# Macaron block with two routed MoE layers: expert outputs stored to one row per token and rank, and summed behind the expert loop

**Trace summary.** The page is one execution under the profiler, slowest core; times in us unless marked ns, Lnnn a source line. Parts: engine busy times, 40 slices in busy tenths (PEclk is TensorE's granted clock), DMA queues, the critical chain, the costliest instruction groups (busy, mean ns, idle before and its releaser), DMA issues. The chain is left out here.

```text
span 2830.9 us, 53406 instructions
## 1 busy us (share of the span) xinstructions
PE 2366.3 (84%) x17192; PEld 2042.6 (72%) x17192; DVE 1889.3 (67%) x3680; ACT 1592.6 (56%) x3017; POOL 1304.2 (46%) x1188
## 2 busy tenths in 40 slices
PE   6975659765899995469999999999999773999994
PEld 5863448643899994348887888888788542999993
DVE  5544546463688885458886886788588562788884
ACT  4332224242688884137775775677577351788883
POOL 0000001067588886035553554455355066688784
PEclk9995579877899997679999999999999887999997
DMA  8444100022688885265000000000000022788885
GB/s 319 172 76 80 37 8 1 18 81 101 185 207 202 204 207 140 68 230 206 0 0 1 0 0 1 1 0 1 1 0 0 18 91 90 210 209 201 200 208 152
DMA packets 197043, 277.90 MB, mean 98 GB/s; under 512 B 51456, under 2 KB 137280, under 8 KB 196800
## 3 DMA queue, kind: packets, MB, share of 16 engines
q1 hardware_dynamic: 132416, 225.37, 26.0%
q0 software_dynamic: 64512, 50.96, 9.4%
HBM read 157.42 MB, written 143.79 MB: 106 GB/s over the span
## 5 line engine op out<-in xcount | busy, mean ns | idle before, releaser
L2119 DVE TENSOR_REDUCE att_bias<-low 128x1 f32<-128x1024 f32 x256 | 312.2, 1220 | 179.7 <-PE low L1905 179.7
L2046 ACT CAST att_turned_hi<-high 128x512 fp32r<-128x512 f32 x512 | 275.5, 590 | 253.4 <-PE high L1915 245.8
L1350 POOL DMA_INDIRECT moe_a_sum<-moe_a_e_y,moe_a_e_row x192 | 310.9, 1619 | 84.6 <-issue 61.3
L1350 POOL DMA_INDIRECT moe_b_sum<-moe_b_e_y,moe_b_e_row x192 | 304.1, 1584 | 91.2 <-issue 67.3
L2160 DVE TENSOR_TENSOR att_turned_lo<-high,att_turned_hi 128x512 fp32r<-128x512 f32 x512 | 327.1, 680 | 1.7 <-ACT att_turned_hi L2046 1.7
L2089 POOL TENSOR_TENSOR att_raw<-att_raw,att_cos 128x512 f32<-128x512 f32 x64 | 82.4, 1287 | 483.2 <-ACT att_raw L2021 483.2
L2025 ACT ACTIVATE att_probs<-low,att_bias 128x1024 f32<-128x1024 f32 x256 | 288.9, 1129 | 17.4 <-DVE att_bias L2119 17.4
L1915 PE MATMUL high<-ident,att_probs 128*128 128x128 f32 x2048 | 266.9, 273 | 0.1
L1915 PEld LDWEIGHTS high<-ident,att_probs 128*128 128x128 f32 x2048 | 237.3, 141 | 38.3 <-issue 1.6
L1926 PE MATMUL high<-att_turned_hi,mla_latent 128*128 128x512 f32 x512 | 217.3, 424 | 1.1 <-DVE att_turned_lo L2160 1.1
L1905 PE MATMUL low<-mla_keys_hi,att_query_hi 128*128 128x512 f32 x512 | 206.9, 404 | 10.0 <-POOL att_query_lo L2093 5.3
(11 more groups left out here) (442 smaller groups left out, 6838.4 us busy)
## 6 DMA issues: line engine op xcount, KB each, us to landing
slots_x<-zero SPq DMA_DIRECT2D x128, 390.0 KB, 5.3
moe_a_e_x<-slots_x SPq DMA_DIRECT2D x64, 390.0 KB, 4.3
moe_b_e_x<-slots_x SPq DMA_DIRECT2D x64, 390.0 KB, 4.8
moe_a_e_w<-in_l_gate_up SPq DMA_DIRECT2D x64, 368.0 KB
moe_b_e_w<-in_l_gate_up SPq DMA_DIRECT2D x64, 368.0 KB
moe_a_e_rows<-in_l_down SPq DMA_DIRECT2D x64, 128.0 KB
moe_b_e_rows<-in_l_down SPq DMA_DIRECT2D x64, 128.0 KB
moe_a_e_rows<-in_l_down SPq DMA_DIRECT2D x128, 48.0 KB
```

Of the source, the lines that this page charges most:

```text
L1350: pool.indirect_dma_start(out=core.sums[name][par], out_offset=bass.IndirectOffsetOnAxis(ap=row[par][:, j:j + 1], axis=0), in_=y[par][:, j ...
L2046: act.copy(turned_hi[par][:, 4 * q:4 * q + 4, j * P:(j + 1) * P], B[4 + q][:, :].rearrange("p (c k) -> p c k", k=P)).then_inc(hi_done[q], 1)
L2119: dve.tensor_reduce(bias[:, j % 2:j % 2 + 1], core.scores[j % 2][:, :], AX, ALU.max, negate=True).then_inc(bias_done, 1)
```

**Timings so far.**

| what | value |
|---|---|
| median of 3 runs | 2830.52 us (2827.97 to 2833.04) |
| profiled execution, its own time | 2832.66 us |
| its span in the profile | 2830.9 us |
| mean granted TensorE clock | 0.899 of full speed |
| PE / DVE / ACT / POOL busy, share of the span | 84% / 67% / 56% / 46% |
| accumulating stores of `moe_b`, first and last start | 2428.0 and 2801.4 us |
| accumulating stores of `moe_a`, first and last start | 737.6 and 1110.7 us |

**Reference program.**

```python
def _L1_ffn_ref(hidden_states, gate_w, w_gate, w_up, w_down, sh_gate, sh_up, sh_down):   # E=64, F=176, D=256
    scores = jax.nn.softmax(x @ gate_w.T, axis=-1)
    topk_w, topk_idx = jax.lax.top_k(scores, 6)
    topk_w = topk_w / (topk_w.sum(-1, keepdims=True) + 1e-20)
    flat_e = topk_idx.reshape(-1); flat_w = topk_w.reshape(-1)
    order = jnp.argsort(flat_e)
    se, st, sw = flat_e[order], order // 6, flat_w[order]
    pos = jnp.arange(A) - offsets[se]                 # place within the expert
    valid = pos < C                                   # C = 384 slots per expert
    buf = jnp.zeros((E, C, D), x.dtype).at[se, pos_c].add(jnp.where(valid[:, None], x[st], 0))
    g = jnp.einsum('ecd,efd->ecf', buf, w_gate)
    u = jnp.einsum('ecd,efd->ecf', buf, w_up)
    eo = jnp.einsum('ecf,edf->ecd', jax.nn.silu(g) * u, w_down)
    gathered = eo[se, pos_c] * (sw * valid.astype(sw.dtype))[:, None]
    y = jnp.zeros_like(x).at[st].add(gathered).reshape(B, S, D)
    return y + _shared_swiglu(hidden_states, sh_gate, sh_up, sh_down)
# in the whole: x = x + 0.5 * _L1_ffn_ref(_layernorm(x), ...)
```

**Change tried.** The two sum arrays per layer give way to one array `terms` with a row for each token and rank (12288 rows of 256 floats), shared by both layers. The row number that travels with a slot is now 6 x token + rank, and the store is a plain indirect DMA without an addition. Since a dropped assignment leaves its row unwritten, all of `terms` (12.6 MB) is cleared ahead of each layer: for `moe_a` in the second small MoE, for `moe_b` in the attention. The combine loads six rows per token, group by group into buffers of their own, and adds them to X in six additions per group instead of two. The conversion of the row numbers on ScalarE is as before.

```diff
-        self.sums = {n: [nc.dram_tensor(f"{n}_sum{i}", [TOKENS, D], F32).ap() for i in range(2)] for n in ("moe_a", "moe_b")}
+        self.terms = nc.dram_tensor("terms", [TOKENS * K1, D], F32).ap()
...
-CLEARED = 16 * (E1 + 2)
+CLEARED = 16 * (E1 + K1)
...
-    for s in core.sums[name]:
-        sp.dma_start(s.rearrange("(p t) d -> p t d", p=P), core.zero[:, 0:1, 0:D].to_broadcast([P, TILES, D])
-                     ).then_inc(core.cleared, 16)
+
+
+def clear_terms(core, sp):
+
+
+    view = core.terms.rearrange("(q p r) d -> q p r d", q=K1, p=P)
+    for q in range(K1):
+        sp.dma_start(view[q], core.zero[:, 0:1, 0:D].to_broadcast([P, TILES, D])).then_inc(core.cleared, 16)
...
-                clear_slots(core, sp, "moe_a")
+                clear_slots(core, sp)
+        else:
+            @block.sync
+            def _(sp):
+                clear_terms(core, sp)
...
-        token = sb("token", [P, TILES])
+        token = sb("token", [P, TILES, K1])
...
                 s.then(dve.tensor_copy(out_rows[g % 2][:, :, :, AT],
-                                       token[:, GT * g:GT * g + GT].unsqueeze(2).to_broadcast([P, GT, K1])))
+                                       token[:, GT * g:GT * g + GT, :]))
...
-                    pool.indirect_dma_start(out=core.sums[name][par],
+                    pool.indirect_dma_start(out=core.terms,
                                             out_offset=bass.IndirectOffsetOnAxis(ap=row[par][:, j:j + 1], axis=0),
-                                            in_=y[par][:, j, :], in_offset=None, bounds_check=TOKENS - 1,
-                                            oob_is_err=False, compute_op=ALU.add).then_inc(added[par], 16)
+                                            in_=y[par][:, j, :], in_offset=None, bounds_check=TOKENS * K1 - 1,
+                                            oob_is_err=False).then_inc(added[par], 16)
...
-        part = [sb(f"part{i}", [P, TILES, D]) for i in range(2)]
+        part = [sb(f"part{g}", [P, GT, K1, D]) for g in range(GROUPS)]
...
-        views = [s.rearrange("(t p) d -> p t d", p=P) for s in core.sums[name]]
+        view = core.terms.rearrange("(t p k) d -> p t k d", p=P, k=K1)
...
             for g in range(GROUPS):
-                for i in range(2):
-                    sp.dma_start(part[i][:, rows(g), :], views[i][:, rows(g), :]).then_inc(loaded[g], 16)
+                sp.dma_start(part[g][:, :, :, :], view[:, rows(g), :, :]).then_inc(loaded[g], 16)
...
-                    sp.wait_ge(summed, 2 * g + 2)
+                    sp.wait_ge(summed, K1 * g + K1)
...
-                dve.wait_ge(loaded[g], 32)
-                s = Steps(dve, summed, 2 * g)
-                for i in range(2):
-                    s.then(dve.tensor_tensor(X[:, rows(g), :], X[:, rows(g), :], part[i][:, rows(g), :], ALU.add))
+                dve.wait_ge(loaded[g], 16)
+                s = Steps(dve, summed, K1 * g)
+                for k in range(K1):
+                    s.then(dve.tensor_tensor(X[:, rows(g), :], X[:, rows(g), :], part[g][:, :, k, :], ALU.add))
...
-            clear_slots(core, sp, "moe_b")
+            clear_slots(core, sp)
+            clear_terms(core, sp)
```

More of the change, by code:

```diff
@@ L278, in _, with clear_slots @@
             dve.memset(core.eps[:, 1:2], RMS_EPS)
-CLEARED = 16 * (E1 + 2)
-def clear_slots(core, sp, name):
+CLEARED = 16 * (E1 + K1)
+def clear_slots(core, sp):
     view = core.slots_x.rearrange("(e p j) d -> e p (j d)", p=P, j=CT)
@@ L2281, in laid_out @@
     a["iota64"] = np.tile(np.arange(E1, dtype=np.float32), (P, 1))
-    a["token"] = np.arange(TOKENS, dtype=np.float32).reshape(TILES, P).T
+    a["token"] = np.arange(TOKENS * K1, dtype=np.float32).reshape(TILES, P, K1).transpose(1, 0, 2)
     a["earlier"] = np.triu(np.ones((P, P), np.float32), 1)
```

**Forecast.** Expert loops were taken as bound by TensorE with GpSimd close beside it, the combines as uncovered. Combine loads 2 x 19, plus 5 for additions, minus 24 from the loops, gave +19 us: 2850 us, range 2832 to 2870 us.

**Outcome.** New time over old: 1.007, so slower.

| what | before | after |
|---|---|---|
| median of 3 runs | 2830.52 us | 2853.84 us (2851.1 to 2854.7) |
| ratio, 95% interval | | 1.007 (1.0056 to 1.0083) |
| profiled execution, its own time | 2832.66 us | 2851.1 us |
| span | 2830.9 us | 2849.3 us |
| POOL busy / DVE busy in the span | 46% / 67% | 39% / 68% |

The kernel became slower by 0.7%. In the two traces the loops give back 10.1 us each and the combines cost 17.1 and 23.5 us more: -20.2 + 40.6 = +20.4 us. The profiled spans differ by 18.4 us. The rest is of the size of the scatter between executions.

What follows compares the result with a forecast made beforehand.

Steps and rivals of the forecast that it cites:

- GpSimd leaves the path and TensorE stands right behind it at 5.70 us per expert: Expert loops: plain stores need 3.9 us per expert, TensorE 5.70 us; 365 us against some 373 us, about 7 us per loop.
- The cost of a plain store: Expert loops: 990 ns per plain indirect store plus 0.30 us of issue, against 1.55 us plus 0.30 us accumulating.
- The loops give 12 us each: Two expert loops: about 7 us from pace, 4 us at the end, perhaps 1 us from landing; -24 us for both.
- The tail of 4 us: End of each loop: the drained backlog and three shorter issues give about 4 us more.
- the landing behind them: End of each loop: a faster landing of the last stores gives perhaps 1 us.
- Each combine costs 19 us more for the loads: Both combines: 12.6 MB at 392 GB/s takes about 33 us where the loads took about 14 us, +19 us each.
- Six additions behind the last group instead of two, +5 us: Last combine: six adds of 1.24 us instead of two for the last group, +5 us before the final store.
- The sum of 24 us for the last combine: Last combine: +19 us for its loads and +5 us for the last group's additions.
- Clearing 12.6 MB costs nothing, as the queue is idle there: Stages ahead of each MoE layer: clearing costs DMA time only where the queue is idle; nothing added to the sum.
- The strongest other side: Both loops: accumulating stores hold them up through two output buffers; 2 x 31 us back against 43, near 2812 us; faster 0.11.

**Why the prediction was right, and which of its steps were off.**

The change replaces two accumulated sums by six stored terms per token. The kernel went from 2830.52 to 2853.84 us, a ratio of 1.007 (1.0056 to 1.0083); forecast were 2850 us. The main cause of the loss is the combine behind each loop: it now loads 12.6 MB instead of 4.2 MB and makes 24 additions instead of 8 while no other work covers them. The two combines grew from 46.9 to 64.0 us and from 20.6 to 44.1 us, 40.6 us together, and the loops gave back 10 us each. With the plain store alone in the kernel before, so without the wider combine, it ran in 0.9931 (0.9915 to 0.9948) of the time, both loops 10 us shorter. With the accumulating store alone put back into the changed kernel, it stood at 1.0149 (1.0132 to 1.0166), both loops at 383 us. The two measured halves, -0.7% and +1.5%, add up to about the whole.

1. *GpSimd leaves the path and TensorE stands right behind it at 5.70 us per expert, which gives back 7 us per loop.* The two engines were named rightly, and the sum came out, but how the time was lost was not as told, so the size is in part luck. The 5.70 us are a single step, taken while TensorE made up for a wait with steps of 5.61 us. In both kernels the usual step is 5.76 us, in 49 of 63 steps of the last loop before and 59 after, and TensorE is busy 100.00 of 100 us in such a stretch of either. At 5.76 us the same working would have given 373 - 64 x 5.76 = 4 us.

   What the kernel before lost, it lost at three places per loop. Every 57th store GpSimd fell behind, by about 1.8 us at the first place of the last loop, and made none of it good. There it held up the landing of its stores, ScalarE (2.19 us) and TensorE (1.79 us, with the clock granted at 0.50 for the 3 us behind it). The three places cost 6.4 us in the last loop. With plain stores GpSimd waits 1.72 us for nearly every expert. That wait took up its one stop of 1.33 us, and no other engine waited.

   GpSimd needed 5.80 us per expert before, not 5.55 us. The cost of a plain store was mis-sized without harm: it became 0.45 us shorter (1584 to 1133 ns), not 0.56 us (from 1.55 us to the 990 ns of the route stage).

   That GpSimd's time can hold the loop is shown by plain stores with a 0.55 us fill behind each: the DMA queues were busy 0.62 against 0.81 before, yet the pace was 6.06 us per expert, as long as GpSimd needed for its own work. That run lengthened GpSimd's time beyond the kernel before (396 us against 382 us for the stretch from the first store to the combine), so it shows the mechanism and not its exact size. Why GpSimd stops, and why the accumulating store there took up to 2.28 us where most took 1.55 us, stays open.

2. *The loops give 12 us each.* They gave 10.1 us each. The 373 us between the first and the last store fell by 11.2 us in the last loop, as forecast for pace and tail together (7 + 4). The tail of 4 us is there as such: the last three experts gave 4.3 us, as GpSimd's last store now starts 4.3 us behind the last matmul instead of 8.7 us. The step that failed is the landing behind them: forecast 1 us faster, it was 1.1 us slower. From the start of the last store to the combine's first load the trace has 8.9 us with the accumulating store and 10.0 us with the plain one.

3. *Each combine costs 19 us more for the loads.* Near in size. The last of the four loads landed 32.4 us behind the issue of the first (seen where only two terms are added), against an estimate of 33 us. The first combine, where the attention's weights queue behind the terms, grew by 17.1 us. With a third of the bytes loaded it took 44.7 us instead of 64.0 us, and with a third of the additions 64.2 us: only the bytes count there.

4. *Six additions behind the last group instead of two, +5 us.* The sum of 24 us for the last combine was right (measured 23.5 us), and the path that it went by is there. A second one of the same length beside it was not seen. VectorE never waited behind the first group: 10.1 us to the first landing, then 24 additions of 1.23 us in a row, 30.2 us. Groups landed every 7.4 us and took 7.5 us to add, so the two paths tie: 32.4 + 7.5 us by the loads, 10.1 + 30.2 us by the additions. The Trainium skill, "VectorE: DVE Perf Modes", section "The TRN2 errata — SBUF-src ops pay a fixed extra latency per instruction", has (N + 151) / 0.96 ns for such an addition of two fp32 operands, which makes an estimate of 1224 ns for 1024 elements per partition; the trace agrees, with 1224 to 1227 ns for each. With four of six additions left out the last combine still took 38.6 us, and with a third of the bytes 39.0 us. Had the additions alone bound it, it would have taken 33 to 36 us with four of six left out.

5. *Clearing 12.6 MB costs nothing, as the queue is idle there.* This held. The scatter into the slots, which waits for it, started with the same idle time of GpSimd around its stores (116.4 us in the first routed layer, 116.5 us before), and the attention with its projections, into which 8.4 MB more were put, took 1081.3 us from its first DVE operation to the next normalisation against 1079.8 us before, and 1083.0 us with the plain store alone in the kernel before, which clears no more than before.

6. *The strongest other side, a wait for the accumulating store through the two output buffers, hidden in TensorE's time per expert.* It was not in the usual step, which is 5.76 us with either store. A wait through these buffers was there at the three places per loop, and it is in the 373 us of loop that the sum started from.

**What to carry to other kernels.**

Before relieving an engine, read how close the next one stands: here GpSimd came to wait 1.72 us per expert, and TensorE, at 98.21 of 100 us busy, let only 10 us per loop through. Read single steps and not only the mean: the 5.86 us per expert before were steps of 5.76 us with three interruptions and a late end. Work moved from a covered loop into a stage that nothing covers is paid in full: three times the bytes and additions cost 40.6 us against 20.2 us gained. Where loads and arithmetic of such a stage overlap and are of one length (32.4 and 30.2 us), cutting one alone gives back only what it has outside the other (5.5 and 5.1 us).

**What the runs showed of the hardware that was not expected.**

- The plain store was followed by a longer end of the loop: 10.0 us from the start of the last store to the combine's first load, against 8.9 to 9.0 us with the accumulating store, in both layers, with either target (the same with accumulating stores onto `terms` and with plain stores onto the sums). The cause stays open.
- On GpSimd, the plain stores of the loop took a mean of 1133 ns (the three of an expert 0.97, 1.12 and 1.31 us), while those of the route stage took 990 ns; with a fill between them most took 0.97 us. What the difference is due to was not tried.
- GpSimd stopped at regular places. With accumulating stores the 61st, 118th and 175th store of each loop took 2.26 to 2.28 us, with up to 1.25 us of idle time in front; with plain stores the 114th came after 1.33 us of idle time and took 0.97 us. The cause stays open.
- After a wait of 1.79 us TensorE's granted clock stood at 0.50 (1.2 GHz) for the next 3 us, where it was 1.00 before the wait.
- A fill of 0.49 us on GpSimd with a wait behind it cost GpSimd about 0.5 us and more beyond its own time, as the next store began 0.86 us behind the fill's end, where a store that follows a store directly begins after 0.30 us.
- The accumulating stores made the software queue move 64512 packets for 50.96 MB over the kernel, the plain ones 27648 packets for 50.86 MB. In the loop the DMA queues were busy 0.81 against 0.66 at the same 204 to 208 GB/s.
